# Re-ordering a planned five-engine kernel (state-space scan, then a routed feed-forward layer): new urgencies and a smaller spacing of the row transfers

**Profiler page.** How to read it: one execution, slowest core, us unless ns; L and a number is a source line. 1 busy time by engine, 2 the same in 40 slices (tenths; PEclk the granted TensorE clock), 3 DMA queues, 4 the chain that set the end, 5 groups by cost and what they waited for, 6 DMA issues and landing times.

```text
span 505.6 us, 9891 instructions
## 1 busy us (share of the span) xinstructions
PE 423.3 (84%) x2902; PEld 327.2 (65%) x2902; DVE 340.5 (67%) x814; ACT 318.4 (63%) x830; POOL 297.1 (59%) x218
## 2 busy tenths in 40 slices
PE   4469999998999999898898699989889999973440
PEld 1146565554465488777786589988889899972330
DVE  4799899999999999999799959434400020015651
ACT  3658583843593787886895488475677676644231
POOL 1167376535889773389594588844454454448650
PEclk8569999999999999999999799999999999995555
DMA  5799978985989799989977999476776878722211
GB/s 146 227 419 347 356 272 306 285 325 143 308 332 381 243 360 330 330 299 398 307 215 262 340 339 337 125 213 181 190 225 183 251 213 223 198 74 69 78 52 41
DMA packets 78946, 125.46 MB, mean 248 GB/s; under 512 B 7848, under 2 KB 51504, under 8 KB 74800
## 3 DMA queue, kind: packets, MB, share of 16 engines
q1 hardware_dynamic: 74800, 116.44, 70.2%
q0 software_dynamic: 4096, 8.40, 5.4%
HBM read 105.94 MB, written 18.87 MB: 247 GB/s over the span
## 4 chain that ended last, share of the span: by engine, by line
PE 30%; DVE 25%; issue 16%; DVEq 9%; ACT 9%; DMA 6%; SPq 2%; POOL 1%; POOLq 0%; ACTq 0%
PE out_ps L1180 9%; DVEq L467 9%; DVE u_ps L856 8%; DVE hs L865 6%; PE hid_ps L1168 5%; PE y_ps L1086 4%; DMA xt<-slots_in 3%; ACT hid_t L783 3%; PE y_ps L1144 3%; PE u_ps L1168 2%; DMA c_rep<-rows_dram 2%; ACT mix L801 1%; PE misc L1138 1%; PE misc L1130 1%; DVE mix L996 1%
## 5 line engine op out<-in xcount | busy, mean ns | idle before, releaser
L612 POOL TENSOR_TENSOR ch<-hs,c_rep 128x1024 f32<-128x1024 f32 x64 | 150.8, 2358 | 67.7 <-DVE hs L865 57.3
L865 DVE TENSOR_TENSOR_SCAN hs<-ab,u_ps 128x512 f32<-128x512 f32 x128 | 150.3, 1205 | 0.1
L735 ACT ACTIVATE ab<-dt,decay 128x512 f32<-128x512 f32 x128 | 89.3, 721 | 38.6 <-DVE hs L865 38.5
L1180 PE MATMUL out_ps<-w_f,hid_t 128*128 x736 | 99.9, 279 | 8.4 <-ACT hid_t L783 4.9
L1180 PEld LDWEIGHTS out_ps<-w_f,hid_t 128*128 128x128 f32 x736 | 89.6, 192 | 13.9 <-issue 12.7
L1144 PE MATMUL y_ps<-none 128*128 128x512 bf16 x399 | 98.2, 382 | 0.0
L628 POOL DMA_INDIRECT slots_in<-x,pos x64 | 63.9, 999 | 39.9 <-PE out_ps L1180 19.1
L783 ACT ACTIVATE hid_t<-hid_ps,w_tile 128x128 f32<-128x128 f32 x236 | 66.9, 374 | 26.8 <-PE hid_ps L1168 19.0
L856 DVE TENSOR_TENSOR u_ps<-b_rep,gx_ps 128x512 f32<-128x512 f32 x128 | 83.0, 680 | 0.9 <-DMA b_rep<-rows_dram 0.7
L1086 PE MATMUL y_ps<-ident,ch 128*128 128x128 f32 x512 | 67.8, 276 | 7.4 <-POOL ch L612 7.2
L1086 PEld LDWEIGHTS y_ps<-ident,ch 128*128 128x128 f32 x512 | 58.6, 142 | 17.7 <-POOL ch L612 13.5
(11 more groups left out here) (126 smaller groups left out, 481.0 us busy)
## 6 DMA issues: line engine op xcount, KB each, us to landing
b_rep<-rows_dram SPq DMA_DIRECT2D x64, 512.0 KB
c_rep<-rows_dram SPq DMA_DIRECT2D x32, 1024.0 KB, 5.4
w_tile<-w_rows SPq DMA_DIRECT2D x92, 258.0 KB
slots_in<-zeros SPq DMA_DIRECT2D x4, 1472.0 KB, 10.6
slots_out<-ot SPq DMA_DIRECT2D x44, 128.0 KB
xt<-slots_in SPq DMA_DIRECT2D x20, 256.0 KB
x<-x SPq DMA_DIRECT2D x8, 256.0 KB, 4.7
out<-mix SPq DMA_DIRECT2D x8, 256.0 KB
```

What stands on the lines that cost most here:

```text
L612: nc.gpsimd.tensor_tensor(ch[:, n % NCH], hs[:, n % NH], c_rep[:, r // 2, 2 * (r % 2):2 * (r % 2) + 2].rearrange("p n t -> p (n t)"), ALU. ...
L735: nc.scalar.activation(ab[:, i % NA], dt[:, b % 2], ACT.Exp, scale=decay[:, 2 * r + h:2 * r + h + 1]).then_inc(s["decayed"], 1)
L865: nc.vector.tensor_tensor_scan(hs[:, n % NH, h * T:(h + 1) * T], ab[:, i % NA], u_ps[i % NU][:], 0.0, ALU.mult, ALU.add).then_inc(s["scann ...
L1180: last = nc.tensor.matmul(out_ps[:, j * D:(j + 1) * D], hid_t[:, q % NHT, c * P:(c + 1) * P], w2_f[:, bass.ds(e * HC * D + c * D, D)], sta ...
```

**Timings so far.**

- median of 3 runs: 508.01 us (505.89 to 510.18)
- the profiled execution: 507.61 us, of which span 505.6 us
- busy share of the span: TensorE 84%, VectorE 67%, ScalarE 63%, GpSimd 59%
- DMA: 125.46 MB, 248 GB/s over the span
- mean granted TensorE clock: 0.922

**Reference program.**

```
# layer 1: selective scan with 16 states for each channel
xn = layernorm(x) * gamma + beta
dt = softplus(xn @ W_dt.T + b_dt);  B, C = xn @ W_B.T, xn @ W_C.T
h[t] = exp(dt[t] * A) * h[t-1] + dt[t] * B[t] * xn[t]      # [128 channels, 16 states]
y[t] = sum over states of C[t] * h[t]  +  D_param * x
# layer 2: 8 experts, the best 2 of each row
weights = softmax(x @ gate_w + gate_b);  values, which = top_k(weights, 2)
expert_out = relu(x @ w1[e] + b1[e]) @ w2[e] + b2[e]
out = sum of values * expert_out[which]
```

**Modification.** One constant and nearly all urgencies are replaced. No step, operation, tile size or buffer is added or taken away, and the durations that the scheduler assumes stay as they are. `ROW_GAP` goes from 2.0 to 1.3, so that the scheduler may put two row DMAs closer together. Of the urgencies, those that the text below speaks of are in this extract (a small number goes first).

```diff
-ROW_DMA, ROW_GAP = ("scatter", "gather"), 2.0
+ROW_DMA, ROW_GAP = ("scatter", "gather"), 1.3
...
-        at(2, "rows", b, 0, ("states", b, 0), ("rows_out", b - 2, 0))
+        at(6, "rows", b, 0, ("states", b, 0), ("rows_out", b - 2, 0))
...
-        at(2, "delta", b, 0, ("rows", b, 0))
-        at(2, "softplus", b, 0, ("delta", b, 0), ("dt_add", b - 1, 0))
+        at(6, "delta", b, 0, ("rows", b, 0))
+        at(7.5, "softplus", b, 0, ("delta", b, 0), ("dt_add", b - 1, 0))
...
-        at(2, "skip_copy", b, 0, ("turn_u", b, 0), ("reduce", n0 - PAIRS - 1, 0))
+        at(11, "skip_copy", b, 0, ("turn_u", b, 0), ("reduce", n0 - PAIRS - 1, 0))
...
-                at(3, "drive", n, h, ("b_spread", n, 0), ("gx", b, 0), ("scan", *before(n, h, NU)))
-                at(1, "decay", n, h, ("dt_add", b, 0), ("scan", *before(n, h, NA)))
-                at(4, "scan", n, h, ("drive", n, h), ("decay", n, h), ("weigh", n - NH, 0))
-            at(1, "weigh", n, 0, ("scan", n, 1), ("spread", b, n % PAIRS // 2), ("reduce", n - NCH, 0))
-            at(0, "reduce", n, 0, ("weigh", n, 0), ("skip_copy", b, 0), ("x1", b - 1, 0))
+                at(6.5, "drive", n, h, ("b_spread", n, 0), ("gx", b, 0), ("scan", *before(n, h, NU)))
+                at(2.5, "decay", n, h, ("dt_add", b, 0), ("scan", *before(n, h, NA)))
+                at(7.5, "scan", n, h, ("drive", n, h), ("decay", n, h), ("weigh", n - NH, 0))
+            at(0.5, "weigh", n, 0, ("scan", n, 1), ("spread", b, n % PAIRS // 2), ("reduce", n - NCH, 0))
+            at(3, "reduce", n, 0, ("weigh", n, 0), ("skip_copy", b, 0), ("x1", b - 1, 0))
...
-                at(2, "scatter", b, r, ("slots", g, 0), ("clear", g, 0))
+                at(3, "scatter", b, r, ("slots", g, 0), ("clear", g, 0))
...
-                at(3, "tile_load", m, 0, ("tile_turn", m - NB, 0),
+                at(4, "tile_load", m, 0, ("tile_turn", m - NB, 0),
...
-                at(5, "tile_turn", m, 0, ("tile_load", m, 0), ("tile_copy", m - 1, 0))
-                at(5, "tile_copy", m, 0, ("tile_turn", m, 0),
+                at(6, "tile_turn", m, 0, ("tile_load", m, 0), ("tile_copy", m - 1, 0))
+                at(9.5, "tile_copy", m, 0, ("tile_turn", m, 0),
...
-            at(6, "tile_up", q, 0, ("tile_copy", LOAD_OF[q], 0), ("tile_weights", q, 0), ("tile_up", q - 1, 0),
+            at(17.5, "tile_up", q, 0, ("tile_copy", LOAD_OF[q], 0), ("tile_weights", q, 0), ("tile_up", q - 1, 0),
...
-            at(4, "tile_relu", q, 0, ("tile_up", q, 0), ("tile_down", q - NHT, 0))
+            at(7.5, "tile_relu", q, 0, ("tile_up", q, 0), ("tile_down", q - NHT, 0))
...
-            at(5, "tile_down", q, 0, ("tile_relu", q, 0), ("tile_pick", q, 0), ("tile_keep", m - 1, 0), ("weights_2", 0, 0),
+            at(6.5, "tile_down", q, 0, ("tile_relu", q, 0), ("tile_pick", q, 0), ("tile_keep", m - 1, 0), ("weights_2", 0, 0),
...
-                at(2, "tile_store", m, 0, ("tile_keep", m, 0))
+                at(11.5, "tile_store", m, 0, ("tile_keep", m, 0))
...
-            at(7, "weigh_turn", b, 0, ("slots", g, 0), ("bias_mix", b - 2, 0))
+            at(8.5, "weigh_turn", b, 0, ("slots", g, 0), ("bias_mix", b - 2, 0))
...
-                at(3, "gather", b, r, *([("weigh", END - 1, 0)] if b >= NYG else []),
+                at(5, "gather", b, r, *([("weigh", END - 1, 0)] if b >= NYG else []),
...
-            at(4, "bias_mix", b, 0, ("weigh_copy", b, 0), ("store", b - NMIX, 0), ("slots", len(GROUPS) - 1, 0),
+            at(0.5, "bias_mix", b, 0, ("weigh_copy", b, 0), ("store", b - NMIX, 0), ("slots", len(GROUPS) - 1, 0),
...
-            at(2, "mix", b, 0, ("bias_mix", b, 0), ("slots", len(GROUPS) - 1, 0))
+            at(9, "mix", b, 0, ("bias_mix", b, 0), ("slots", len(GROUPS) - 1, 0))
...
-            at(2, "result", b, 0, ("mix_shift", b, 0))
-            at(2, "add", b, 0, ("result", b, 0))
+            at(8, "result", b, 0, ("mix_shift", b, 0))
+            at(4.5, "add", b, 0, ("result", b, 0))
```

More of the change, by code:

```diff
@@ L123, in before @@
         return (2 * n + h - far) // 2, (2 * n + h - far) % 2
-    at(0, "weights_2", 0, 0, scan_of(2 * PAIRS))
+    at(2.5, "weights_2", 0, 0, scan_of(2 * PAIRS))
     for g in range(len(GROUPS)):
-        at(5, "clear", g, 0, scan_of(PAIRS * FIRST[g] + 6))
+        at(3, "clear", g, 0, scan_of(PAIRS * FIRST[g] + 6))
     for b in range(1, SEQS):
-        at(2, "stats", b, 0)
-    at(2, "scales_all", 0, 0, *(("stats", b, 0) for b in range(1, SEQS)))
-    at(2, "shift_all", 0, 0, ("scales_all", 0, 0))
+        at(2.5, "stats", b, 0)
+    at(1.5, "scales_all", 0, 0, *(("stats", b, 0) for b in range(1, SEQS)))
+    at(16, "shift_all", 0, 0, ("scales_all", 0, 0))
     for b in range(SEQS):
@@ L134, in tasks @@
         due = scan_of(n0 - PAIRS)
[L135 to L138, removed]
-        at(2, "rows", b, 0, ("states", b, 0), ("rows_out", b - 2, 0))
-        at(1, "rows_out", b, 0, ("rows", b, 0), ("b_spread", n0 - PAIRS - 1, 0), ("spread", b - 2, NC - 1))
-        at(2, "delta", b, 0, ("rows", b, 0))
-        at(2, "softplus", b, 0, ("delta", b, 0), ("dt_add", b - 1, 0))
[L143 to L146, removed]
-        at(2, "skip_copy", b, 0, ("turn_u", b, 0), ("reduce", n0 - PAIRS - 1, 0))
+        at(3, "norm", b, 0, ("shift_all", 0, 0) if b else ("softplus", -1, 0), due)
+        at(3.5, "turn", b, 0, ("norm", b, 0))
+        at(1.5, "channels", b, 0, ("turn", b, 0), ("gx", b - 2, 0))
+        at(0, "states", b, 0, ("channels", b, 0))
+        at(6, "rows", b, 0, ("states", b, 0), ("rows_out", b - 2, 0))
+        at(5, "rows_out", b, 0, ("rows", b, 0), ("b_spread", n0 - PAIRS - 1, 0), ("spread", b - 2, NC - 1))
+        at(6, "delta", b, 0, ("rows", b, 0))
+        at(7.5, "softplus", b, 0, ("delta", b, 0), ("dt_add", b - 1, 0))
+        at(1, "dt_add", b, 0, ("softplus", b, 0), ("decay", n0 - PAIRS - 1, 1))
+        at(4, "gx", b, 0, ("dt_add", b, 0), ("drive", n0 - 1, 1))
+        at(5.5, "norm_u", b, 0, ("turn_u", b - 1, 0), ("softplus", b, 0))
+        at(4.5, "turn_u", b, 0, ("norm_u", b, 0), ("reduce", n0 - PAIRS - 1, 0))
+        at(11, "skip_copy", b, 0, ("turn_u", b, 0), ("reduce", n0 - PAIRS - 1, 0))
         for q in range(NC):
-            at(2, "spread", b, q, ("rows_out", b, 0), ("weigh", n0 - PAIRS + 2 * q + 1, 0))
+            at(4.5, "spread", b, q, ("rows_out", b, 0), ("weigh", n0 - PAIRS + 2 * q + 1, 0))
         for n in range(n0, n0 + PAIRS):
@@ L158, in tasks @@
-        at(1, "y_stats", b, 0, ("reduce", n0 + PAIRS - 1, 0))
[L159 to L166, removed]
@@ new lines, in tasks @@
+        at(1, "y_stats", b, 0, ("reduce", n0 + PAIRS - 1, 0))
+        at(3, "y_scale", b, 0, ("y_stats", b, 0))
+        at(0, "x1", b, 0, ("y_scale", b, 0))
+        at(6.5, "x1_scale", b, 0, ("x1", b, 0))
+        at(0, "x1_shift", b, 0, ("x1_scale", b, 0))
+        at(1.5, "x2", b, 0, ("x1_shift", b, 0), *(("scatter", b - NX2, r) for r in range(TOPK * K)))
+        at(4, "gate_turn", b, 0, ("x2", b, 0))
+        at(2.5, "gate_copy", b, 0, ("gate_turn", b, 0))
+        at(2.5, "gate_logits", b, 0, ("gate_copy", b, 0))
@@ L168, in tasks @@
+        at(3, "gate_bias", b, 0, ("gate_logits", b, 0))
     for g in range(len(GROUPS)):
         late = LAST[g] == SEQS - 1
[L170 to L176, removed]
+        at(3.5, "gate_max", g, 0, ("gate_bias", LAST[g], 0))
@@ L177, in tasks @@
+        at(4.5, "gate_exp", g, 0, ("gate_max", g, 0))
+        at(3, "softmax", g, 0, ("gate_exp", g, 0))
+        at(1.5, "second", g, 0, ("softmax", g, 0))
+        at(1.5, "count", g, 0, ("second", g, 0))
+        at(4.5, "starts", g, 0, ("count", g, 0))
+        at(5, "slots", g, 0, ("starts", g, 0))
         for b in range(FIRST[g], LAST[g] + 1):
             for r in range(TOPK * K):
-                at(2, "scatter", b, r, ("slots", g, 0), ("clear", g, 0))
+                at(3, "scatter", b, r, ("slots", g, 0), ("clear", g, 0))
@@ L188, in tasks @@
             at(2, "tile_weights", q, 0, ("slots", g, 0), ("tile_relu", q - NW, 0))
-            at(6, "tile_pick", q, 0, ("slots", g, 0), ("tile_turn", LOAD_OF[q], 0), ("tile_up", q - 1, 0))
-            at(6, "tile_up", q, 0, ("tile_copy", LOAD_OF[q], 0), ("tile_weights", q, 0), ("tile_up", q - 1, 0),
+            at(2, "tile_pick", q, 0, ("slots", g, 0), ("tile_turn", LOAD_OF[q], 0), ("tile_up", q - 1, 0))
+            at(17.5, "tile_up", q, 0, ("tile_copy", LOAD_OF[q], 0), ("tile_weights", q, 0), ("tile_up", q - 1, 0),
@@ L195, in tasks @@
                ("tile_down", q - 1, 0))
             if q == STORES[m][1] + STORES[m][2] - 1:
-                at(4, "tile_keep", m, 0, ("tile_down", q, 0), ("tile_store", m - NO, 0))
-                at(2, "tile_store", m, 0, ("tile_keep", m, 0))
+                at(5, "tile_keep", m, 0, ("tile_down", q, 0), ("tile_store", m - NO, 0))
+                at(11.5, "tile_store", m, 0, ("tile_keep", m, 0))
         for b in range(FIRST[g], LAST[g] + 1):
```

(20 more changed lines are left out.)

1 line of the change is left out of this document (removed).

**Forecast.** VectorE bounds up to 325 us, TensorE to 455, no engine in the last 50.6 us. Sum: 507.6 - 13.2 + 7 - 3 = 498.4, forecast 498 us, own range 490 to 507, 8 in 10 from 482 to 511.

**After the run.** Faster: a run takes 4.2% less time than it did.

The changed kernel takes 488.0 us (median of 4 runs, 484.3 to 494.4) where the kernel before takes 508.6: a ratio of 0.958, interval 0.950 to 0.965. Measured once more on another chip it took 490.5 us beside 508.3, ratio 0.966 (0.963 to 0.969). So the gain is 18 to 21 us, on the side that was forecast, but about twice the 9.6 us between 507.6 and the forecast of 498. Ratios, intervals and the medians of the table further down leave out slow runs, over 1.5% longer than the fastest of their kernel: one run of the changed kernel (494.4 us, its first profile), two of gap_alone (504.0 and 504.7 us, the latter its profile), one of after_turn_late (501.9 us) and one of turn_alone (507.2 us). The rows here are from the second profile of the changed kernel, of 489.6 us with a span of 487.5.

A forecast was written before the change was run, and what follows sets the result against it.

The forecast's parts named there:

- The tail: After the last tile: closer row DMAs leave 16 gathers in place of 24, a gain of 13.2 us.
- Both edits needed: End of kernel: without `weigh_turn` before `tile_up`, earlier gathers would be worth little, since mixes still stand behind the tiles.
- The moved work, +7 us: TensorE's tile stage: the work of four mixes moves in, nearly its plain sum of 7.6 us, +7 us (0 to 13).
- Earlier scatters, -3 us: Scan stage: group 0's last scatter 4.6 us sooner, tiles start earlier, worth 1.7 tiles; -3 us (0 to -5).
- the scan stage heals too: Rival, scan stage: in-order waits there also go, another 6 to 14.5 us, 484 to 492 us; chance 0.22.
- The moved mixes: Rival, tile stage: mixes moved onto TensorE eat the gain at the upper price of 13 us, 508 us; chance 0.17.
- Further in-order waits in the scan stage: Rival: `tile_turn` and a group's first gather wait, 5.0 to 6.0 us each; slower, 520 us with four; chance 0.15.
- row DMAs could not run closer than 2 us: Case within a rival of chance 0.17: the smaller spacing would then do nothing; 1.25 us in the tail stood against it.
- closer row DMAs make other transfers land later: Loads and stores: nothing added for it, though ten scan-stage loads each 1.8 us later would cost 18 us.
- At nothing: Steps moved ahead or back on all engines, such as `skip_copy`, `rows` and `softplus`: booked at no cost or gain.

The follow-up runs named there:

- gap_alone: The kernel before with only the row DMA spacing `ROW_GAP` changed from 2.0 to 1.3, all urgencies old; 498.9 us, ratio 0.982.
- after_turn_late: The changed kernel with the urgency of `weigh_turn` at 18 in place of 8.5, behind `tile_up` again; 496.7 us, ratio 0.979.
- turn_alone: The kernel before with only the urgency of `weigh_turn` changed from 7 to 5.5, spacing still 2.0; 500.6 us, ratio 0.988.
- gather_wide: The changed kernel with spacing 2.0 after a gather and 1.3 after a scatter; 494.4 us, ratio 0.973.
- scatter_wide: The changed kernel with spacing 2.0 after a scatter and 1.3 after a gather; 504.3 us, ratio 0.994.
- urgencies_alone: The changed kernel with `ROW_GAP` back at 2.0, all new urgencies kept; 504.0 us, ratio 0.991.
- gap_and_turn: The kernel before with `ROW_GAP` at 1.3 and one urgency changed, `weigh_turn` from 7 to 5.5; 492.0 us, ratio 0.968.
- g0_wide: The changed kernel with spacing 2.0 after the scatters of group 0 alone; 487.8 us, ratio 0.960.
- g1_wide: The changed kernel with spacing 2.0 after the scatters of group 1 alone; 496.3 us, ratio 0.976.
- other_list: The changed kernel's spacing of 1.3 with 57 lines of urgencies other than in the changed kernel; 492.5 us, ratio 0.968.
- g3_wide: The changed kernel with spacing 2.0 after the scatters of group 3 alone; 496.1 us, ratio 0.978.

**Why the prediction was right and wrong.**

*The tail: right in size, in mechanism only in part.* Predicted were 16 gathers and two mixes behind the last tile, 13.2 us. Measured: 54.3 - 40.8 = 13.5 us. The first gather came 4.25 us after the start of the last `tile_down` (3.8 assumed), and the rest after the last gather took 17.5 us in place of 18.5. Between the last scan and the last tile the row DMAs went 1.49 us apart (1.37 forecast). But the prediction booked the whole 13.2 us under the row DMAs, and `weigh_turn` as a cost alone. By turn_alone, `weigh_turn` takes 9.2 us off the tail with 21 gathers still behind the last tile, since the chain of mixes had held up the gathers and the end. And closer gathers are not needed for the 16: gather_wide and scatter_wide both have 16, so that either kind of row DMA at 1.3 is enough (with both at 2.0, in urgencies_alone, it is 19).

*Both edits needed: half right.* The sentence that the earlier gathers are worth little while `weigh_turn` stands behind the tiles holds by after_turn_late: 16 gathers behind the last tile, and still 52.6 us to the end. The other way round it does not hold: the one urgency is worth 7.4 us at the old spacing (turn_alone) and 6.9 at the new (gap_and_turn against gap_alone).

*The moved work, +7 us: too dear.* The work itself was as sized (L1121 and L1130 in the tile stage: 2.98 us before, 10.09 after, +7.1 against 7.6). What was too dear is "I take nearly the plain sum": it cost 4.7 us by after_turn_late, and three mixes cost 1.0 by turn_alone. Against after_turn_late TensorE's busy time rose by 6.0 us and its idle time fell from 4.6 to 3.3.

*Earlier scatters, -3 us: the step that failed.* With it the sum had the last `tile_down` 4 us later than before, and it came 4.6 us sooner. The mechanism is there but was sized at the wrong group. I worked it out from group 0, whose sixteen scatters did end 5.5 us sooner (164.4 against 169.9, 4.6 forecast). Its first `tile_up` nevertheless stayed put (182.9 against 183.5, "5 us sooner" forecast), and g0_wide shows that nothing hangs on it. At group 1, which I only named in "if later groups keep up", the scatters end 13.4 us sooner, and four tiles in place of 1.7 move ahead of the last scan. Three of them go back in g1_wide, which costs 5.8 to 8.5 us by the medians and 7.8 us of tile stage. At group 0 the first load was issued 2.2 us sooner (171.8 against 173.9) and its `tile_turn` ran 1.9 us sooner, but `tile_up` kept its place on TensorE, with fillers ahead of it; what holds it there was not tried.

*The sum with measured terms.* Between the two profiles: tail -13.5; four tiles at 2 us, -8; moved work +4.7; the last scan 2.9 us later, +2.9; together -13.9 of the 18.1 us of span. The rest, about 4 us, is for the most part idle time of TensorE in the tile stage: 8.0 us before, 116.8 - 112.2 = 4.6 already in after_turn_late, without the moved mixes. What took it out is open. TensorE's waits for `tile_relu` (L783) there, 3.5 us before and 0.6 now, are gone in gap_and_turn and turn_alone too (0.2 us at most), so they don't hang on the long list. Why the last scan comes later is open as well.

*The rivals.* The time lies where "the scan stage heals too" had it, but not for that reason: the last scan is 2.9 us later than before, and VectorE's busy time in the scan stage is nearly the same. GpSimd's wait at the first gather did shrink, from 9.6 to 2.2 us (that gather is now at 277.1), yet VectorE's wait for `y_ps` stayed at 6.3 us. So the rival's chain from one wait to the other does not hold. The moved mixes ate a third of the tail's gain, not all of it. Further in-order waits in the scan stage did not decide, and that row DMAs could not run closer than 2 us falls with the runs of 1.27. Whether closer row DMAs make other transfers land later was not separated by any run.

*At nothing.* `skip_copy` behind all tile work, and the order of `rows` and `softplus`, cost nothing that other_list, with both moved again, would show; neither was changed by itself. That on VectorE everything still precedes `drive` was a slip: `shift_all`, which runs once, went from 2 to 16. That the last group's scatters have to keep pace with TensorE was in none of my steps; it decided 6 to 8 us in g3_wide.

**What to carry to other kernels.**

When a list scheduler's constant is changed, work out its effect for every group or round that it acts on, and look for the one where the engine behind it is running fillers or waiting for loads; the first group is not the typical one. A chain at the end has several strands (here gathers on one engine, mixes over three): shortening one is worth only what the next strand allows, so look at both ends of the same step in the trace before adding gains up. Work that moves into a "full" stage can cost less than its sum as long as that stage still shows idle time of the full engine: here 4.7 us for 7.1.

**What the runs showed of the hardware.**

Indirect row DMAs of 128 rows left GpSimd 1.25 to 1.27 us apart in the changed kernel, in a run of 12 (332.3 to 346.3 us, DMA share 0.84 in the 15 us from 332.3) and in one of 16 (451.0 to 470.1 us, share 0.22), so here the spacing of 2.0 was the scheduler's only. In g3_wide TensorE stood idle for 3.4 us ahead of the `tile_turn` at 398.2 us. The granted clock was 1.00 from 390 to 395 us, 0.63 from 395 to 400, 0.68 from 400 to 405 and 1.00 again from 405 to 410, so for a part of those 10 us it was at the lower of its two levels, 1.2 GHz; the turn took 1.12 us, where 0.60 is usual at 1.00. The tile stage of g3_wide is 8.4 us longer than that of the changed kernel, more than the wait itself.
